# Wide attention: where in a pair the key projection, the maxima and the values are made

**Profiler page.** One profiled execution on the slowest core, in us unless ns is written; L12 is line 12 of the kernel. 1 busy time (PEld: TensorE's weight loads), 2 busy tenths in 40 slices (PEclk: granted clock), 3 DMA queues, 4 the chain that ended last, 5 costly groups with the idle time before them and its releaser, 6 DMA issues. The chain is left out here.

```text
span 2469.2 us, 42438 instructions
## 1 busy us (share of the span) xinstructions
PE 2012.4 (81%) x12552; PEld 1019.1 (41%) x12714; DVE 1722.5 (70%) x3996; ACT 1061.2 (43%) x1981; POOL 640.8 (26%) x1122
## 2 busy tenths in 40 slices
PE   3687888867648988888888989847998989979996
PEld 1344444435524444444444445322233333327774
DVE  4477767747636776877778776847888888844666
ACT  0454545533314433334333433303666666644342
POOL 1122222211124544544444545520000000000000
PEclk9899989978859999999999999966999999989998
DMA  2400000000012222222222212100000000000000
GB/s 51 107 11 11 10 11 10 10 1 0 0 39 65 65 53 53 63 52 61 55 58 51 60 50 65 40 0 10 12 8 10 9 9 9 9 1 5 8 8 13
DMA packets 91639, 72.01 MB, mean 29 GB/s; under 512 B 22113, under 2 KB 89313, under 8 KB 91489
## 3 DMA queue, kind: packets, MB, share of 16 engines
q1 hardware_dynamic: 91488, 70.25, 11.7%
HBM read 8.60 MB, written 2.10 MB: 4 GB/s over the span
## 5 line engine op out<-in xcount | busy, mean ns | idle before, releaser
L482 ACT ACTIVATE last_probs<-banks 128x512 f32<-128x512 f32 x512 | 282.3, 594 | 161.9 <-PE banks L638 127.4
L361 DVE TENSOR_REDUCE last_neg_max<-banks 128x2 f32<-128x1024 f32 x256 | 309.4, 1221 | 56.9 <-PE banks L548 52.8
L1477 ACT ACTIVATE wide_probs<-banks 128x512 f32<-128x512 f32 (+1 forms) x384 | 200.9, 524 | 338.3 <-PE banks L1577 334.7
L1326 DVE TENSOR_REDUCE wide_neg_max<-banks 128x1 f32<-128x128 f32 (+3 forms) x512 | 229.7, 470 | 82.0 <-PE banks L1499 70.3
L482 ACT ACTIVATE first_probs<-banks 128x512 f32<-128x512 f32 (+1 forms) x384 | 190.4, 523 | 194.1 <-PE banks L638 188.3
L361 DVE TENSOR_REDUCE first_neg_max<-banks 128x2 f32<-128x256 f32 (+3 forms) x256 | 204.2, 821 | 85.6 <-PE banks L552 84.0
L1341 DVE RECIPROCAL wide_inverse<-banks 128x128 f32<-128x128 f32 x256 | 241.3, 946 | 8.8 <-PE banks L1522 8.6
L1577 PE MATMUL banks<-wide_q,wide_k 128*128 128x512 bf16 (+2 forms) x1016 | 205.4, 305 | 9.3 <-DMA wide_q<-wide_max_t 6.8
L1511 PE MATMUL banks<-wide_probs,wide_v 128*64 128x512 f32 (+3 forms) x1024 | 183.9, 460 | 3.2 <-POOL wide_probs L1301 3.2
L638 PE MATMUL banks<-last_q_alone,last_qkt 128*128 128x512 bf16 x483 | 167.7, 389 | 23.0 <-ACT last_probs L482 8.7
L548 PE MATMUL banks<-last_qkt,last_q_alone 128*128 128x512 bf16 x490 | 156.5, 399 | 26.0 <-DVE last_neg_max L361 15.1
(11 more groups left out here) (266 smaller groups left out, 3727.9 us busy)
## 6 DMA issues: line engine op xcount, KB each, us to landing
wide_q<-wide_part_high SPq DMA_DIRECT2D x128, 128.0 KB, 2.4
wide_k<-wide_part_high SPq DMA_DIRECT2D x256, 64.0 KB, 2.0
wide_q<-wide_part_low SPq DMA_DIRECT2D x128, 64.0 KB, 2.0
wide_k<-wide_part_low SPq DMA_DIRECT2D x128, 64.0 KB, 2.0
first_q_alone<-first_qkt SPq DMA_DIRECT2D x32, 128.0 KB, 2.6
last_q_alone<-last_qkt SPq DMA_DIRECT2D x32, 128.0 KB, 2.5
first_q_alone<-first_max_t SPq DMA_DIRECT2D x128, 2.0 KB
wide_q<-wide_max_t SPq DMA_DIRECT2D x128, 2.0 KB
```

Of the source, the lines that this page charges most:

```text
L361: nc.vector.tensor_reduce(s.neg_max[:, g, c, 2 * half:2 * half + 2], PS[:, bank:bank + 2, 0:keys], AX.X, ALU.max, negate=True).then_inc(s. ...
L482: nc.scalar.activation(s.probs[:, n % KEPT * GH + j, 0:width], PS[:, ST + j % 2, 0:width], ACT.Exp, scale=scale).then_inc(s.exp_done.sem, 1)
L1326: nc.vector.tensor_reduce(s.neg_max[:, p, c, a:a + 1], PS[:, n % 2, 0:P * (c + 1)], AX.X, ALU.max, negate=True).then_inc(s.row_max.sem, 1)
L1477: nc.scalar.activation(s.probs[:, sub, 0:width], PS[:, ST + i % 2, 0:width], ACT.Exp, scale=scale).then_inc(s.exp_done.sem, 1)
```

**Old kernel.**

- time, median of 3: 2471.07 us (2470.72 to 2474.32)
- span of the profiled execution: 2469.2 us
- PE busy: 2012.4 us (81%)
- DVE busy: 1722.5 us (70%)
- ACT busy: 1061.2 us (43%)
- POOL busy: 640.8 us (26%)
- DMA, hardware queue: 70.25 MB, 11.7% of 16 engines

**Reference program.**

```python
def _L1_attn_ref(x, Wq, Wk, Wv, Wo, gamma, beta):
    q = jnp.einsum('bsd,hde->bhse', x, Wq)
    k = jnp.einsum('bsd,hde->bhse', x, Wk)
    v = jnp.einsum('bsd,hde->bhse', x, Wv)
    scores = jnp.einsum('bhse,bhte->bhst', q, k)
    causal = jnp.tril(jnp.ones((S, S), dtype=bool))
    scores = jnp.where(causal, scores / jnp.sqrt(jnp.float32(E)), jnp.float32(-jnp.inf))
    attn = jax.nn.softmax(scores, axis=-1)
    out = jnp.einsum('bhst,bhte->bhse', attn, v)
    heads = out.transpose(0, 2, 1, 3).reshape(B, S, H * E)
    y = x + heads @ Wo
    ...  # normalisation with gamma and beta
```

**Modification.** The key projection moves from place 1 to place 2 of a pair, the maxima from 3 to 4, the values from 4 to 5. The query stays at place 0. Where the values meet another step in the same place (the output projection in pair 1, the new tokens in pair 4), they come first. All five engines follow the new order, as all read it from `beside`.

```diff
     def beside(self, p, sub, kind):
 
         names = []
-        if sub in (0, 1, 4):
+        if sub in (0, 2, 5):
             ahead = p + self.AHEAD
-            names.append(({0: "q", 1: "k", 4: "v"}[sub], ahead // PAIRS, ahead % PAIRS))
-        if sub == 3:
+            names.append(({0: "q", 2: "k", 5: "v"}[sub], ahead // PAIRS, ahead % PAIRS))
+        if sub == 4:
             names.append(("max", (p + 1) // PAIRS, (p + 1) % PAIRS))
```

**Predicted.** The prediction took the chain from key projection through SyncE's key and maxima copies to bind each next pair. Some 50 us from plain pairs plus 15 us from the others gave 2,535 us, range 2,490 to 2,565.

**Outcome.** New time over old: 1.0125, so slower.

The changed kernel takes 2504.85 us (2504.21 to 2505.66), against 2472.58 us for the kernel before in the same comparison: ratio 1.0125, 95% interval 1.0110 to 1.0139. It is slower by 32 us. The profiled executions span 2469.2 us before and 2502.5 us after, and from the first scores of the wide stage to those of its last pair it is 862.6 us before (738.37 to 1601.01) and 893.5 us after (737.53 to 1631.03): 30.9 of the 33.3 us lie there.

The account below looks back on a forecast made before the run.

Parts of the forecast that it names:

- The wait at the staging bank goes: Wide stage, before the key projection: TensorE's 72.9 us wait for VectorE to read the query from the one staging bank should go.
- The maxima have no slack: Plain pair: from key projection to landed maxima takes 8.92 us, the pair 12.13 us, leaving this chain 0.09 us of slack.
- The row-score fill ahead of the key projection waits for VectorE's reduction of place 1: Place 2: the second fill needs that reduction, ending 4.08 us into the pair, so the projection starts at about 4.6 us.
- 36 plain pairs times 1.4 us: Wide stage: four to five of eight pairs are plain, some 36 over 64, each 1.4 us longer, 50 us in all.
- the head: Plain pair, from its start to the key projection: predicted at about 4.6 us after the change, against 3.12 us before.
- the tail: Plain pair, from key projection through SyncE's queue to landed maxima and the next pair: 8.92 us.
- the 15 I had estimated: Pairs carrying norm steps, the output projection or the new tokens: estimated to lose 15 us in all.

**Why the prediction was right in its cause and twice too large.**

**Main cause.** The kernel is slower because the key projection starts later in the pair, and from it hangs a chain that ends at the start of the next pair: high and low part, six key copies at about 0.64 us each in SyncE's queue, two copies of maxima behind them, 1.76 us until TensorE starts. Moving only the key projection to its new place, with maxima and values left where they were, makes 2502.4 us, ratio 1.0109, of the 1.0125 of the whole change. With only the two low key copies put behind the maxima copies, and the projection as late as ever, the changed kernel took 2485.2 us, ratio 1.0044; the same reordering in the kernel before is worth nothing (1.0000). So of the 32 us that the kernel lost, about 20 are the late landing of the maxima behind the key copies. With the key projection put ahead of the two row-score fills of its new place (3.14 instead of 4.31 us into the pair), the changed kernel took 2468.8 us, ratio 0.9969. That takes back the whole loss, but it shortens both the chain and the fills' waits for VectorE (73.7 to 44.4 us), so it does not say which of the two the rest is.

**The wait at the staging bank goes.** Right: TensorE's wait at the key projection fell from 74.6 to 4.2 us. That alone was no gain, since 51 us of waits came up at the fills and 36 us at the maxima.

**The maxima have no slack.** Right: in a plain pair (one without norm steps, output projection or new tokens) I had read 1.76 us from the issue of the second maxima copy to the next pair's start, and 1.67 us where TensorE did nothing but wait for it, so 0.09 us of slack. After, plain pairs start 1.76 us after the second copy's issue and wait 1.1 us for it.

**The row-score fill ahead of the key projection waits for VectorE's reduction of place 1.** Right, but my time was slightly late: I put the projection at 4.6 us, since the reduction had ended 4.08 us into the pair before the change. It ended 4.08 us in (1155.70 less 1151.62) again, but the projection followed at 4.31.

**The step that failed: 36 plain pairs times 1.4 us.** I forecast 2,535 us, about 64 us more than before, and 50 of these were 36 plain pairs that lose 1.4 us each. Both factors were too large. In the plain pairs the head was 0.3 us shorter than I put it, and the tail 0.25 us shorter (8.67 instead of 8.92): the key's first copy came 2.47 us after the projection's start instead of 2.73. So a plain pair lost 0.85 us. And I counted four to five of eight pairs as plain; only pairs 5, 6 and 7 behaved so, in seven of the eight turns (a turn is one sequence; the last makes no keys there), besides a few pairs of the first and last turn. These 21 pairs lost 18.6 us where I had put 50. All other pairs together lost 12.3 us net, near the 15 I had estimated, but as a sum of losses and gains that I had not foreseen. Over the six middle turns pairs 5 to 7 lose 16.1 us, pair 3 loses 9.9, pairs 1 and 2 lose 7.6, pairs 0 and 4 gain 11.4; in sum 22.2 us. First and last turn add 8.7, together 30.9. I had looked at one plain pair's rows and multiplied.

**Pairs 0 and 4, and what their wait was worth.** Before the change the key projection waited about 2.0 us in pair 0, in five of the turns, and 2.5 us in pair 4, and after it neither wait is there. Yet removing the wait was worth almost nothing by itself: in pair 4 the projection now starts 5.27 us after the pair's first scores, where it had started 4.63 after them with the wait. In the two middle turns in which TensorE's granted clock stayed at 1.00 behind the wait, pair 4 took 14.40 and 14.15 us before, and it takes 14.19 in the mean after; in the other four the clock fell to 0.55 to 0.60 behind the wait and the pair took 15.7. Pair 0 took 12.90 to 13.19 us without such a fall, 14.61 to 14.84 with it, and takes 13.02 after. So what these pairs gained is the clock that no longer falls there, and pair 3 lost part of this again.

**Maxima and values a place later.** I gave them no term. By themselves, with the key back at its old place, they cost 0.44% (2486.1 us): the maxima then exist 9.98 us into a plain pair and the pair takes 12.43 us. In the whole change the queue covers this in plain pairs: with the key projection alone moved, the maxima exist 8.10 us into the pair, with everything moved 9.65, and in both the second copy is issued at 11.22 us.

**What stays open.** The 11 us that did not come back with the low key copies behind the maxima (2485.2 against 2474.4 us) are not assigned by a run; in its profile pair 3 is still 2.1 us longer than before the change. Nor is the difference between 2468.8 us and the 2458 us that I expected with the projection ahead of the fills.

**What to carry to other kernels.**

Before a step is moved to where its wait is shorter, follow what it starts, to the next thing that TensorE waits for: here a transfer queue with eight copies stood between, and 0.09 us of slack at its end. Small copies that gate the next round belong ahead of large ones that nobody needs yet, and a producer that feeds such a queue belongs at the front of its place, ahead of fills that can wait for another engine. Where the rounds differ, read one of each kind before multiplying, and more than one turn of each: the same pair took 15.5 us in one turn and 16.8 in another.

**What the hardware showed.**

**A queue's issue time is work.** In a plain pair the copies of 2 to 128 KB take 0.46 to 0.69 us each in SyncE's queue. The six key copies, from 1158.40 us on, hold it for 3.8 us before the first 2 KB copy of maxima is issued at 1162.16, while the DMA engines are busy only 24% of the pair. The Trainium skill, in "DMA: Bandwidth & Descriptors", section "Issuing engines are not separate DMA queues", says that initiating on several engines saves only the sequencer's time, "usually small relative to the DMA itself". By this trace it is a third of the 1.76 us from issue to use (0.61), and putting two key copies behind the maxima moved the kernel by 0.8%. The Trainium skill's page "SBUF — State Buffer", section "The DMA setup-cost knee", gives a transfer a roughly fixed 2 us whatever its size; here the 2 KB maxima needed 1.67 to 1.81 us from issue to the matmul that waited for them before and after the change (1.85 to 1.95 with the low key copies behind them), 64 KB 2.0 us and 128 KB 2.4, so the trace agrees roughly.

**A long wait of TensorE can be paid twice.** The views below are cut around the 2.89 us wait of pair 3 after the change and the 2.47 us wait of pair 4 before (window, its length, busy time of PE, PEld, DVE, ACT and POOL, then the granted clock, DMA share and GB/s):

```profile
1124.00:1127.50 3.50, 0.66 (x6) 0.31 (x4) 3.30 (x12) 0.60 (x1) 1.29 (x4) 1.00 0.38 92
1127.50:1131.30 3.80, 3.75 (x8) 0.90 (x8) 2.14 (x5) 0.60 (x1) 0.00 (x0) 0.55 0.07 19
...
1151.60:1164.60 13.00, 11.22 (x70) 5.24 (x69) 9.13 (x17) 5.31 (x10) 6.16 (x13) 1.00 0.24 61
```

```profile
1128.70:1132.50 3.80, 3.79 (x13) 1.32 (x14) 2.02 (x4) 0.60 (x1) 0.00 (x0) 0.57 0.42 104
```

After the wait the granted clock is 0.55 to 0.57 for 3.8 us, near the lower of TensorE's two levels (1.2 of 2.4 GHz), and the key projection takes 2.07 us instead of 1.1. By my estimate the 3.8 us hold 1.7 us less work at 0.55 (3.8 x 0.45). The plain pair (last row of the first view) has waits of 0.7 and 1.1 us in it and keeps 1.00.

But the fall does not come behind every such wait. One turn earlier the same wait stands in pair 3 of the kernel after, and the clock stays at 1.00:

```profile
1012.96 0.28 PE L1497 MATMUL banks<-wide_k,wide_q 128*128 128x256 bf16 x1 [2.89 <-DVE wide_neg_max L1326]
```

```profile
1012.90:1016.70 3.80, 3.74 (x18) 1.23 (x18) 2.91 (x9) 1.20 (x2) 0.14 (x1) 1.00 0.08 19
```

This pair takes 15.51 us; in the other five middle turns the clock falls (0.55 to 0.59) and pair 3 takes 16.25 to 16.77, 16.47 in the mean; before the change it took 14.66. So the longer wait costs about 0.85 us there, and the clock about 1.0 us more where it falls, less than the estimate of 1.7. In the kernel before, 8 of the 12 waits of 1.97 to 2.47 us at the key projection were followed by a fall; in the kernel after, 6 of the 7 waits of 2.9 to 3.0 us at the fill of pair 3, and one at the start of the stage. Each count is of one profiled execution, and what decides whether the clock falls is not shown. With 8 falls in the stage before and 7 after, the clock does not explain the 31 us that the stage lost. It moved from pairs 0 and 4 to pair 3.

**Engines stand still at the loop's turn.** In pair 0 of a turn VectorE waits 1.9 to 2.3 us for nothing that the profile shows, in five of the eight turns before the change and in four after. The rows are of the kernel before:

```profile
1065.79 0.29 DVE L1326 TENSOR_REDUCE wide_neg_max<-banks 128x1 f32<-128x128 f32 x1 [1.94 <-issue]
...
1066.73 1.70 PE L1536 MATMUL banks<-wide_xt,wide_wk 128*128 128x512 f32 x2 [1.98 <-DVE wide_part_low L1372]
```

The profiles of two variants, the one with only the maxima and values moved and the one with the low key copies behind the maxima, have no such stall; their profiled executions are 7 us faster than their medians. When ScalarE was given two copies a pair to issue, VectorE's stall was gone too, but ScalarE stood 4.1 to 4.4 us in pair 0 of four turns, with no copy issued in that time. Elsewhere in the turn it stood 1.40 us behind two such copies, 1.2 of them for issuing the two. What either engine waits for in pair 0 is not shown by any run.
